# A two-layer graph network on one core: rounding paced by a signal of the gathers, one-hots compared in PSUM, chunks 1, 5, 9 and 13 unsplit

## The chip, the core and the metric

The kernel runs on one core of a Trainium2 chip. The metric is the device time of one execution in microseconds, from the median of several runs. The core has five engines that run side by side and meet only at semaphores: PE (TensorE, matrix products into PSUM), DVE (VectorE), ACT (ScalarE), POOL (GpSimd) and SP (SyncE, which here only issues transfers). POOL issues the gathers. DVE, ACT and PE can read and write PSUM as this kernel uses it; POOL works on SBUF.

## The reference

Two layers over a graph of 6250 nodes with 512 features and 100000 edges `src -> dst`, which arrive sorted by `dst`. Layer 0 sums the features of each node's neighbours, divides by their count, multiplies the node's own features and the mean by two 512 x 512 matrices, normalises, applies a relu and adds the input. Layer 1 normalises first, does the same kind of sum and product, a relu, and adds the residual. A layer norm follows each layer. Everything is float32.

```python
agg = jax.ops.segment_sum(x[s], d, num_segments=n)
cnt = jax.ops.segment_sum(jnp.ones(s.shape[0], x.dtype), d, num_segments=n)
agg = agg / jnp.maximum(cnt, 1.0)[:, None]
h = x @ w_self.T + agg @ w_neigh.T + bias
mu = jnp.mean(h, axis=-1, keepdims=True)
var = jnp.mean(jnp.square(h - mu), axis=-1, keepdims=True)
hn = (h - mu) * jax.lax.rsqrt(var + LN_EPS) * gamma + beta
return jax.nn.relu(hn)                       # layer 0
...
h = _layer_norm(node_feature, gamma, beta)   # layer 1
summed = jax.ops.segment_sum(h[src], dst, num_segments=n)
...
out = mean @ W_l.T + b_l + h @ W_r.T
out = jax.nn.relu(out)
return out + residual
...
x = _layernorm(x + _L0_gnn_ref(x, edge_index, ...), axis=-1)
x = _layernorm(x + _L1_gnn_ref(x, edge_index, ...), axis=-1)
```

## The kernel before

The nodes are cut into `NT` = 50 tiles of `PN` = 125. The edges of a tile are cut into `MAIN` = 16 chunks of 128 edges, and a 17th (`TAIL`), which only 8 of the 50 tiles need in each layer. Layer 0 runs over all tiles, then layer 1 does: 100 tiles and 1,608 gathers with 8 more for the tails. One tile's turn is called a period; its places c = 0 to 15 are the chunks.

A chunk goes through four engines:

- POOL issues `gather(t, c)` (L368), an indirect transfer that brings the 128 source rows, 512 features each, from HBM (`x` in layer 0, `h1` in layer 1) into slot c of `rows`. It first waits until the chunk of the tile before has left the slot: `s_low` for a split chunk, `s_used` for an unsplit one (L386 to L389).
- ACT rounds the rows to a shorter format that PE multiplies in one pass: `high[:, i % 8]` (L513), after it has waited for the landing `s_row[c]` and for a free one of eight slots.
- DVE subtracts to get the rest: `low = rows - high` (L696).
- PE sums the rows by destination node: it multiplies the chunk's one-hot matrix `hot[:, c]` with `high` and then with `low` into `psA` (L453, L454). In layer 0 a product with ones counts edges into `psC` (L442). For the chunks in `WHOLE`, which are 1, 4 and the tail, ACT and DVE do nothing and PE multiplies the float32 rows themselves (L457); each such product stands as two matmuls in the trace.

DVE makes the one-hots (L678) four chunks at a time at places 0, 4, 8 and 12: it compares `iota`, the numbers 0 to 127 in SBUF, with `key`, the edges' destinations less the tile's first node. `key` is made at the start of the period.

The rest of a tile is done one and two periods later, interleaved place by place on each engine (`dense_step`, `norm_step`, called in `period`): at place 0 PE transposes the tile's own features into `psX` (L474) and ACT copies them to `xT` at place 5 (L520); at 7 ACT scales the sum into `agg` (L524); at 9 PE transposes it into `psT` (L480), and ACT copies it to `aT` at 12 (L530); PE multiplies with the weights at places 6 to 9 and 12 to 15 (L462). DVE and ACT do the norms: in layer 0 `hb` (place 3, from psH), `hg` (4), `ha` (7), `u` (8), `hs` (9), `h1o` (15) on DVE; in layer 1 `ha` (7, from psH) and `u` (8). ACT's squares stand at places 5 (layer 0) and 10, `x1o` at 15. SP stores the results and loads the windows of `src` and `dst` and the tiles' own features.

Each engine's order is written by hand, and every engine works through its list in order. Layer 1 can't begin to gather before all of `h1` is stored.

Of the kernel before, what the change touches and what calls it, by code (L numbers as in the profile page):

```python
# [25 lines left out]
I32 = mybir.dt.int32  # L26
# [15 lines left out]
WHOLE = (1, 4, TAIL)  # L42
# [6 lines left out]
FAR = 1.0e6  # L49
DX = D + 2  # L50
# [3 lines left out]
C_THRC, C_BASE, C_DUMP = 640, 641, 641 + NT  # L54
# [4 lines left out]
def constants(np):  # L59
    c = np.zeros((128, C_ALL), np.float32)  # L60
    p = np.arange(128)
    c[:, C_ID:C_ID + 128] = np.eye(128)
    c[:, C_IOTA:C_IOTA + 128] = p
    thr = np.where(p < HI, PN * p, PN * (p - HI + 1))
    c[:, C_THR:C_THR + 128] = thr
    c[:, C_TRI:C_TRI + 128] = p[None, :] < p[:, None]
    c[:, C_ONE:C_ONE + 128] = 1.0
    c[:, C_THRC] = thr
    c[:, C_BASE:C_BASE + NT] = PN * np.arange(NT)
    c[:, C_DUMP] = N + p  # L70
    c[:, C_EPS] = EPS
    return c
# [45 lines left out]
def build(nc, x, src, dst, wT, vecs, consts, out, h1, x1, sums):  # L118
    with ExitStack() as ctx:
# [93 lines left out]
        psT = pb("psT", [128, KC, 128])  # L213
# [10 lines left out]
        s_used = sem("s_used")  # L224
# [114 lines left out]
        def _(pool):  # L339
# [6 lines left out]
            for L in range(2):  # L346
# [27 lines left out]
                for t in range(NT):  # L374
                    n = t + L * T
                    if L == 0:
                        pool.wait_ge(s_win[t % 2], 64 * (t // 2 + 1))
                    if n == 0:
                        pool.wait_ge(s_landed, 1)
                    tail = pool.value_load(tails[0:1, t:t + 1], min_val=0, max_val=1)  # L380
                    for c in range(MAIN):
                        if c == MAIN - 1:
                            wait(pool, s_used, n * MAIN)
                            with pool.If(tail):
                                gather(t, TAIL)
# [4 lines left out]
                        gather(t, c)  # L390

        @block.tensor
        def _(pe):
            pe.wait_ge(s_const, 16)
            pe.wait_ge(s_before, 1)
            pe.matmul(psT[:, 0, 0:1], before[:, :], ones[0:125, 0:1], start=True, stop=True).then_inc(s_pcount, 1)
            pe.wait_ge(s_falls, 1)
            pe.matmul(psT[0:1, 0, 0:1], falls[:, :], ones[0:125, 0:1], start=True, stop=True).then_inc(s_pfalls, 1)
# [7 lines left out]
            for L in range(2):  # L406
                with pe.If(flag):
                    with pe.Fori(0, GT) as g:
                        n = g + L * GT
                        pe.wait_ge(s_gf, n + 1)  # L410
                        pe.matmul(psT[0:125, 0, 0:125], gf[:, 0:1].to_broadcast([125, 125]), ident[0:125, 0:125],
# [6 lines left out]
                def visit(t, k, c):  # L418
# [6 lines left out]
                    pe.wait_ge(s_hot, n * GROUPS + c // GROUP + 1)  # L425
# [41 lines left out]
                def dense_step(t, k, j, c):  # L467

                    n = t + L * T
                    if c == C_OWNT:  # L470
                        pe.wait_ge(s_xs[k], 16 * (j + 1) if L == 0 else 16 * (NT // 2) + 32 * (j + 1))
                        wait(pe, s_xT, n)
                        for q in range(KC):
                            m = pe.transpose(psX[:, q, 0:PN], xs[0:PN, k, q * 128:(q + 1) * 128], ident[0:PN, 0:PN])  # L474
                        m.then_inc(s_xt, 1)
                    if c == C_MEANT:
                        pe.wait_ge(s_agg, n + 1)
                        wait(pe, s_aT, n)
                        for q in range(KC):
                            m = pe.transpose(psT[:, q, 0:PN], agg[0:PN, k, q * 128:(q + 1) * 128], ident[0:PN, 0:PN])  # L480
# [22 lines left out]
        def _(act):  # L503
# [3 lines left out]
            for L in range(2):  # L507
                def split(t, k, c):
# [67 lines left out]
        def _(v):  # L576
# [10 lines left out]
            v.wait_ge(s_const, 16)  # L587
            link(v.tensor_copy(ones2[:, :], ones[:, 0:2]))
# [5 lines left out]
            link(v.tensor_scalar(rowf[:, :], psT[:, 0, 0:1], 124.0, None, ALU.min))  # L594
# [16 lines left out]
            link(v.tensor_scalar(flags[:, 0:1], psT[0:1, 0, 0:1], 0.5, None, ALU.is_gt))  # L611
# [6 lines left out]
            v.tensor_scalar(base[:, :], cst[:, C_BASE:C_BASE + NT], far[:, 0:1], None, ALU.add).then_inc(s_base, 1)  # L618
# [12 lines left out]
            def general(L):  # L631
                v.memset(ext[:, :], 0.0).then_inc(s_extz, 1)
                with v.Fori(0, GT) as g:
# [4 lines left out]
                    v.tensor_scalar(same[:, :], psT[0:125, 0, 0:125], gf[:, 0:1], None, ALU.is_equal).then_inc(s_same, 1)  # L638
# [15 lines left out]
            for L in range(2):  # L654
# [17 lines left out]
                def one_hots(t, k, g):  # L672
# [5 lines left out]
                    v.tensor_tensor(hot[:, first:end, :], cst[:, None, C_IOTA:C_IOTA + 128].to_broadcast(shape),  # L678
# [114 lines left out]

                over_periods(v, period)
# [28 lines left out]
```

## Time and profile before

| | |
|---|---|
| median of 3 runs | 2292.48 us (2291.92 to 2295.51) |
| the profiled execution | 2300.73 us, its span 2298.9 us |
| granted TensorE clock, mean | 0.922 of 2.4 GHz |
| PE busy | 1915.4 us, 83% |
| POOL busy | 1713.5 us, 75% |
| DVE busy | 1515.7 us, 66% |
| ACT busy | 1234.5 us, 54% |
| gathers, share of the 16 DMA engines | 60.8% |
| other transfers, share | 12.1% |
| waits of DVE's `low` for ACT's `high` | 672.3 us |
| waits of ACT's `high` for landings | 711.8 us (367.5 and 344.3) |
| waits of POOL ahead of a gather | 543.5 us |

A busy engine is one that executes an instruction; POOL's busy time is that in which it issues gathers. In the tables of the next but one section, times are in us from the span's start unless marked ns; "idle before" is the idle time of the engine just before an instruction, and what stands behind the arrow is what ended it. "issue" is time in which the engine waited for nothing that the profile shows.

### The profile page before, as it was taken

The page shows a single profiled execution, that of the slowest core. Times are in us where ns is not written, and L with a number is a line of the kernel's source. Part 1 is how long each engine was busy: PE and PEld are TensorE (multiplying, and loading weights), DVE is VectorE, ACT ScalarE, POOL GpSimd, SP SyncE. Part 2 cuts the span into 40 slices and gives each one's busy share as a digit, 9 for nine tenths or more (in the row PEclk, how much of TensorE's full clock was granted, in tenths as well). Part 3 has the DMA queues.
Part 4 walks back from the last instruction along what each step waited for, and adds up shares of the span by engine and source line. Part 5 has one row for each costly group of instructions (what it writes and reads, how often), then busy time and mean ns, then how long its engine had stood idle before and what let it go on. Part 6 is the DMA issues. An engine that isn't in the chain of part 4 may idle for free.

```text
span 2298.9 us, 31172 instructions
## 1 busy us (share of the span) xinstructions
PE 1915.4 (83%) x6448; PEld 1111.3 (48%) x6449; DVE 1515.7 (66%) x3191; ACT 1234.5 (54%) x2402; POOL 1713.5 (75%) x1622
## 2 busy tenths in 40 slices
PE   3888888989988889889857888888888888888877
PEld 2555555555555545555523444444444544444443
DVE  4777777767777777767646665666666665665654
ACT  2555565545555555556535555555555555565554
POOL 4777777777777777777727777777777777777773
PEclk8999999898999999999979999999999999998988
DMA  5777777777777777777737777777777777777774
GB/s 202 239 227 216 214 238 223 210 221 218 225 220 216 213 231 224 229 218 223 230 114 210 225 238 228 229 240 236 223 244 235 232 233 238 228 231 233 236 232 127
DMA packets 199177, 508.68 MB, mean 221 GB/s; under 512 B 57521, under 2 KB 57521, under 8 KB 198762
## 3 DMA queue, kind: packets, MB, share of 16 engines
q0 software_dynamic: 129360, 424.14, 60.8%
q1 hardware_dynamic: 69786, 84.25, 12.1%
q14 instruction: 26, 0.21, 0.0%
q8 instruction: 5, 0.08, 0.0%
HBM read 469.86 MB, written 38.40 MB: 221 GB/s over the span
## 4 chain that ended last, share of the span: by engine, by line
DMA 30%; POOL 26%; PE 21%; issue 12%; ACT 5%; DVE 5%; POOLq 1%; ACTq 0%; DVEq 0%; SPq 0%
POOL rows L368 26%; DMA rows<-x,wsrc 15%; DMA rows<-h,wsrc 14%; PE psH L462 9%; PE psA L453 5%; PE psA L454 4%; ACT high L513 4%; DVE low L696 3%; ACT squares L535 1%; POOLq L380 1%; PE psT L480 1%; PE psA L457 1%; PE psA L439 1%; PE psC L442 1%; ACT xT L520 1%
## 5 line engine op out<-in xcount | busy, mean ns | idle before, releaser
L696 DVE TENSOR_TENSOR low<-rows,high 128x512 fp32r<-128x512 f32 x1400 | 940.6, 690 | 674.4 <-ACT high L513 672.3
L513 ACT ACTIVATE high<-rows 128x512 fp32r<-128x512 f32 x1400 | 834.7, 623 | 764.0 <-DMA rows<-x,wsrc 367.5
L368 POOL DMA_INDIRECT rows<-x,wsrc x808 | 884.2, 1094 | 259.6 <-issue 220.0
L368 POOL DMA_INDIRECT rows<-h,wsrc x808 | 827.5, 1024 | 284.0 <-issue 244.1
L453 PE MATMUL psA<-high,hot 128*125 128x512 f32 x1400 | 823.3, 588 | 175.6 <-DVE low L696 120.9
L454 PE MATMUL psA<-low,hot 128*125 128x512 f32 x1400 | 579.9, 414 | 0.0
L453 PEld LDWEIGHTS psA<-high,hot 128*125 128x125 f32 x1400 | 278.2, 199 | 528.4 <-issue 306.2
L442 PE MATMUL psC<-ones,hot 128*125 128x2 f32 x800 | 342.1, 428 | 145.9 <-DVE low L696 121.9
L462 PE MATMUL psH<-w,xT 128*125 128x512 f32 x800 | 440.7, 635 | 1.5 <-issue 1.5
L462 PE MATMUL psH<-w,aT 128*125 128x512 f32 x800 | 435.7, 629 | 0.0
L442 PEld LDWEIGHTS psC<-ones,hot 128*125 128x125 f32 x800 | 159.3, 199 | 360.2 <-DVE low L696 199.6
L454 PEld LDWEIGHTS psA<-low,hot 128*125 128x125 f32 x1400 | 280.6, 200 | 101.6 <-issue 93.1
L678 DVE TENSOR_TENSOR hot<-cst,key 128x512 fp32r<-128x512 f32 (+1 forms) x400 | 287.1, 718 | 12.9
L457 PE MATMUL psA<-rows,hot 128*125 128x512 f32 x400 | 225.0, 645 | 0.0
L462 PEld LDWEIGHTS psH<-w,aT 128*125 128x125 f32 x800 | 157.0, 196 | 44.9 <-issue 2.9
L462 PEld LDWEIGHTS psH<-w,xT 128*125 128x125 f32 x800 | 153.2, 202 | 36.5 <-issue 4.0
L535 ACT ACTIVATE squares<-u,nmean 125x512 f32<-125x512 f32 x100 | 72.2, 722 | 97.6 <-DVE nmean L684 97.6
L520 ACT ACTIVATE xT<-psX 128x500 f32<-128x500 f32 x100 | 58.3, 583 | 94.0 <-PE psX L474 93.9
L530 ACT ACTIVATE aT<-psT 128x500 f32<-128x500 f32 x100 | 58.4, 584 | 72.8 <-PE psT L480 72.0
L558 ACT ACTIVATE x1o<-u,shift,rstd 125x512 f32<-125x512 f32 x100 | 80.0, 800 | 1.0 <-DVE shift L760 1.0
L524 ACT ACTIVATE agg<-psA,rcnt 125x512 f32<-125x512 f32 x100 | 68.0, 680 | 13.7 <-DVE rcnt L714 13.5
L457 PEld LDWEIGHTS psA<-rows,hot 128*125 128x125 f32 x400 | 67.5, 201 | 7.1 <-DVE hot L678 0.9
(81 smaller groups left out, 871.3 us busy)
## 6 DMA issues: line engine op xcount, KB each, us to landing
rows<-x,wsrc POOLq DMA_INDIRECT x808, 5.3
rows<-h,wsrc POOLq DMA_INDIRECT x808, 5.6
xs<-x SPq DMA_DIRECT2D x50, 250.0 KB
x<-x1o SPq DMA_DIRECT2D x50, 250.0 KB
h<-h1o SPq DMA_DIRECT2D x50, 250.0 KB
xs<-h SPq DMA_DIRECT2D x50, 250.0 KB
xr<-x SPq DMA_DIRECT2D x50, 250.0 KB
out<-x1o SPq DMA_DIRECT2D x50, 250.0 KB
```

Of the source, the lines that this page charges most:

```text
L368: pool.indirect_dma_start(rows[:, c, :], None, table[L], bass.IndirectOffsetOnAxis(ap=wsrc[:, column:column + 1], axis=0)).then_inc(s_row[ ...
L442: pe.matmul(psC[0:PN, k, 0:2], hot[:, c, 0:PN], ones2[:, :], start=first, stop=last)
L453: pe.matmul(psA[0:PN, k, :], hot[:, c, 0:PN], high[:, b, :], start=first, stop=False)
L454: pe.matmul(psA[0:PN, k, :], hot[:, c, 0:PN], low[:, b, :], start=False, stop=last).then_inc(s_used, 1)
L457: pe.matmul(psA[0:PN, k, :], hot[:, c, 0:PN].bitcast(F32), rows[:, c, :], start=first, stop=last).then_inc(s_used, 1)
L462: m = pe.matmul(psH[0:PN, k, :], source[:, k, q, 0:PN], w[:, L, s, q, :], start=(s == 0 and q == 0), stop=(s == 1 and q == KC - 1))
L513: act.activation(high[:, i % PARTS, :], rows[:, c, :], ACT.Copy).then_inc(s_high, 1)
L520: act.activation(xT[:, k, :, 0:PN], psX[:, :, 0:PN], ACT.Copy).then_inc(s_xT, 1)
L535: act.activation(squares[0:PN, :], rows_sb, ACT.Square, bias=nmean[0:PN, b:b + 1], accum_out=spread[0:PN, b:b + 1]).then_inc(s_spread[b], 1)
L558: act.activation(x1o[0:PN, k, :], u[0:PN, :], ACT.Identity, bias=shift[0:PN, :], scale=rstd[0:PN, 1:2]).then_inc(s_x1, 1)
L678: v.tensor_tensor(hot[:, first:end, :], cst[:, None, C_IOTA:C_IOTA + 128].to_broadcast(shape), key[:, k, first:end, None].to_broadcast(sha ...
L696: v.tensor_tensor(low[:, i % PARTS, :], rows[:, c, :], high[:, i % PARTS, :].bitcast(F32), ALU.subtract).then_inc(s_low, 1)
```

## The change

Four things are changed.

- `s_desc`: every gather of a main chunk now also signals this semaphore from the engine, when it has been issued. ACT's rounding of chunk c of a tile waits, besides for landing and slot, until the gather five places later has signalled (`LAG` = 5; places past 15 are the next tile's). Five memsets behind each layer's last gather give the signals that the last five chunks wait for.
- The one-hots compare with `psI`, a copy of `iota` in PSUM. To have its bank free, `psT` is gone, and both transposes use `psX`.
- One-hots are made at places 13 (for the next tile), 1, 5 and 9, the keys of the next tile at place 12 (`HOT_AT`, `KEY_AT`).
- `WHOLE` is 1, 5, 9, 13 and the tail: 12 chunks of a tile are split, 4 are not.

The diff, cut to its core:

```diff
-WHOLE = (1, 4, TAIL)
+WHOLE = (1, 5, 9, 13, TAIL)
...
+LAG = 5
+HOT_AT = (13, 1, 5, 9)
+KEY_AT = 12
...
+        spare = sb("spare", [125, 2 * LAG], I32)
...
-        psT = pb("psT", [128, KC, 128])
+        psI = pb("psI", [128, KC, 128])
...
                 def gather(t, c):
                     column = t * CH + c
                     pool.indirect_dma_start(rows[:, c, :], None, table[L],
-                                            bass.IndirectOffsetOnAxis(ap=wsrc[:, column:column + 1], axis=0)).then_inc(s_row[c], 16)
+                                            bass.IndirectOffsetOnAxis(ap=wsrc[:, column:column + 1], axis=0),
+                                            engine_sem=s_desc if c < MAIN else None).then_inc(s_row[c], 16)
...
+                for q in range(LAG):
+                    pool.memset(spare[:, L * LAG + q:L * LAG + q + 1], 0).then_inc(s_desc, 1)
...
-                    pe.wait_ge(s_hot, n * GROUPS + c // GROUP + 1)
+                    pe.wait_ge(s_hot, n * GROUPS + L + c // GROUP + 1)
...
                         wait(pe, s_xT, n)
+                        wait(pe, s_aT, n)
...
                         pe.wait_ge(s_agg, n + 1)
-                        wait(pe, s_aT, n)
+                        pe.wait_ge(s_xT, n + 1)
                         for q in range(KC):
-                            m = pe.transpose(psT[:, q, 0:PN], agg[0:PN, k, q * 128:(q + 1) * 128], ident[0:PN, 0:PN])
+                            m = pe.transpose(psX[:, q, 0:PN], agg[0:PN, k, q * 128:(q + 1) * 128], ident[0:PN, 0:PN])
...
                     wait(act, s_used, last_in_slot(n, i))
+                    act.wait_ge(s_desc, n * MAIN + L * LAG + c + 1 + LAG)
                     act.activation(high[:, i % PARTS, :], rows[:, c, :], ACT.Copy).then_inc(s_high, 1)
...
+            v.tensor_copy(psI[:, 0, :], iota).then_inc(s_iota, 1)
...
-                    v.tensor_tensor(hot[:, first:end, :], cst[:, None, C_IOTA:C_IOTA + 128].to_broadcast(shape),
+                    v.tensor_tensor(hot[:, first:end, :], psI[:, 0:1, :].to_broadcast(shape),
                                     key[:, k, first:end, None].to_broadcast(shape), ALU.is_equal).then_inc(s_hot, 1)
...
-                    if chunks:
-                        keys(t, k, j)
                     for c in range(MAIN):
                         if chunks:
-                            if c % GROUP == 0:
-                                one_hots(t, k, c // GROUP)
+                            if c == KEY_AT:
+                                keys(t + 1, 1 - k, j + k)
+                            if c in HOT_AT:
+                                g = HOT_AT.index(c)
+                                one_hots(t + (g == 0), k if g else 1 - k, g)
                             if c in SPLIT:
                                 split(t, k, c)
...
+                v.wait_ge(s_iota, 1)
+                keys(0, 0, 0)
+                one_hots(0, 0, 0)
                 over_periods(v, period)
```

## Rows read from the trace of the kernel before

**Rows 1.** Timeline of POOL: start us, length us, operation, [idle before <- releaser]

```profile
0.73 0.10 POOL L340 MEMSET dall<- 125x1 int32 x1 [0.29 <-POOLq L814]
24.55 0.94 POOL L368 DMA_INDIRECT rows<-x,wsrc  x1 [13.63 <-issue]
...
33.30 0.95 POOL L368 DMA_INDIRECT rows<-x,wsrc  x1 [0.30 <-issue]
...
1153.52 1.13 POOL L368 DMA_INDIRECT rows<-x,wsrc  x1 [0.30 <-issue]
1192.71 0.95 POOL L368 DMA_INDIRECT rows<-h,wsrc  x1 [38.06 <-issue]
...
2265.16 0.95 POOL L368 DMA_INDIRECT rows<-h,wsrc  x1 [0.30 <-issue]
```

**Rows 2.** Groups by line and shape: busy us, mean ns | idle before us

```profile
L696 DVE TENSOR_TENSOR low<-rows,high 128x512 fp32r<-128x512 f32 x1400 | 940.6, 690 | 674.4 <-ACT high L513 672.3
L368 POOL DMA_INDIRECT rows<-x,wsrc x808 | 884.2, 1094 | 259.6 <-issue 220.0 <-DVE low L696 25.0 <-PE psA L454 14.6
...
L368 POOL DMA_INDIRECT rows<-h,wsrc x808 | 827.5, 1024 | 284.0 <-issue 244.1 <-DVE low L696 30.5 <-PE psA L454 9.4
...
L741 DVE TENSOR_TENSOR ha<-psH,vec 125x512 f32<-125x512 f32 x50 | 34.2, 683 | 7.7 <-PE psH L462 7.7
```

**Rows 3.** Timeline of DVE and POOL from 636.8 us (layer 0)

```profile
636.82 1.28 DVE L696 TENSOR_TENSOR low<-rows,high 128x512 fp32r<-128x512 f32 x2
...
637.78 1.15 POOL L368 DMA_INDIRECT rows<-x,wsrc  x1 [0.30 <-PE psA L454]
...
638.97 0.75 DVE L774 SCALAR_TENSOR_TENSOR h1o<-hs,scale,vec 125x512 f32<-125x512 f32 x1
639.23 1.31 POOL L368 DMA_INDIRECT rows<-x,wsrc  x1 [0.31 <-issue]
```

**Rows 4.** Timeline of DVE and POOL at 508 us, an operation on PSUM

```profile
507.95 0.68 DVE L725 CUSTOM_DVE_ANT_0 hb<-psH,vec 125x512 f32<-125x512 f32 x1
508.34 0.94 POOL L368 DMA_INDIRECT rows<-x,wsrc  x1 [0.30 <-DVE low L696]
```

**Rows 5.** Timeline of DVE and POOL from 610.0 us

```profile
610.03 2.16 POOL L368 DMA_INDIRECT rows<-x,wsrc  x1 [0.30 <-issue]
...
610.69 0.68 DVE L747 SCALAR_TENSOR_TENSOR u<-ha,xs 125x512 f32<-125x512 f32 x1
```

**Rows 6.** PE in layer 0: timeline, and last the group of transposes

```profile
601.50 1.10 PE L457 MATMUL psA<-rows,hot 128*125 128x512 f32 x2
...
617.47 0.17 PE L442 MATMUL psC<-ones,hot 128*125 128x2 f32 x1
...
618.05 0.17 PE L442 MATMUL psC<-ones,hot 128*125 128x2 f32 x1
...
618.62 1.02 PE L462 MATMUL psH<-w,aT 128*125 128x512 f32 x2
...
620.06 1.02 PE L462 MATMUL psH<-w,aT 128*125 128x512 f32 x2
...
L480 PE MATMUL psT<-cst,agg 125*128 125x125 f32 x400 | 59.1, 269 | 0.0
```

**Rows 7.** A window of layer 0: us, busy us by engine, PEclk, DMA share, GB/s

```profile
50.00:1150.00 1100.00, 964.72 (x3522) 585.57 (x3521) 800.40 (x1782) 607.66 (x1255) 860.77 (x786) 0.93 0.74 223
```

**Rows 8.** Transfers by issue: count, median us to landing

```profile
rows<-x,wsrc POOLq DMA_INDIRECT x808, 5.3
```

**Rows 9.** Timeline of ACT and DVE from 604.8 us (layer 0)

```profile
604.80 0.63 ACT L513 ACTIVATE high<-rows 128x512 fp32r<-128x512 f32 x1 [7.89 <-DMA rows<-x,wsrc]
...
605.46 0.69 DVE L696 TENSOR_TENSOR low<-rows,high 128x512 fp32r<-128x512 f32 x1 [4.56 <-ACT high L513]
...
605.81 0.71 ACT L535 ACTIVATE squares<-hb,nmean 125x512 f32<-125x512 f32 x1
...
606.84 1.13 ACT L513 ACTIVATE high<-rows 128x512 fp32r<-128x512 f32 x2
```

More of the change, by code:

```diff
@@ L68, in constants @@
     c[:, C_THRC] = thr
-    c[:, C_BASE:C_BASE + NT] = PN * np.arange(NT)
+    c[:, C_BASE:C_BASE + NT + 1] = PN * np.arange(NT + 1)
     c[:, C_DUMP] = N + p
@@ L395, in _ @@
             pe.wait_ge(s_before, 1)
-            pe.matmul(psT[:, 0, 0:1], before[:, :], ones[0:125, 0:1], start=True, stop=True).then_inc(s_pcount, 1)
+            pe.matmul(psX[:, 0, 0:1], before[:, :], ones[0:125, 0:1], start=True, stop=True).then_inc(s_pcount, 1)
             pe.wait_ge(s_falls, 1)
-            pe.matmul(psT[0:1, 0, 0:1], falls[:, :], ones[0:125, 0:1], start=True, stop=True).then_inc(s_pfalls, 1)
+            pe.matmul(psX[0:1, 0, 0:1], falls[:, :], ones[0:125, 0:1], start=True, stop=True).then_inc(s_pfalls, 1)
             pe.wait_ge(s_startc, 1)
@@ L410, in _ @@
                         pe.wait_ge(s_gf, n + 1)
-                        pe.matmul(psT[0:125, 0, 0:125], gf[:, 0:1].to_broadcast([125, 125]), ident[0:125, 0:125],
+                        pe.matmul(psX[0:125, 0, 0:125], gf[:, 0:1].to_broadcast([125, 125]), ident[0:125, 0:125],
                                   start=True, stop=True).then_inc(s_gd, 1)
@@ L529, in dense_step @@
                         act.wait_ge(s_at, n + 1)
-                        act.activation(aT[:, k, :, 0:PN], psT[:, :, 0:PN], ACT.Copy).then_inc(s_aT, 1)
+                        act.activation(aT[:, k, :, 0:PN], psX[:, :, 0:PN], ACT.Copy).then_inc(s_aT, 1)
                 def deviation(n, b, rows_sb):
@@ L593, in _ @@
             v.wait_ge(s_pcount, 1)
-            link(v.tensor_scalar(rowf[:, :], psT[:, 0, 0:1], 124.0, None, ALU.min))
+            link(v.tensor_scalar(rowf[:, :], psX[:, 0, 0:1], 124.0, None, ALU.min))
             v.tensor_copy(rowi[:, :], rowf[:, :]).then_inc(s_rowi, 1)
@@ L610, in _ @@
             v.wait_ge(s_pfalls, 1)
-            link(v.tensor_scalar(flags[:, 0:1], psT[0:1, 0, 0:1], 0.5, None, ALU.is_gt))
+            link(v.tensor_scalar(flags[:, 0:1], psX[0:1, 0, 0:1], 0.5, None, ALU.is_gt))
             link(v.tensor_scalar(flags[:, 1:2], longest[:, :], CAP + 0.5, None, ALU.is_gt))
@@ L637, in general @@
                     v.wait_ge(s_gd, n + 1)
-                    v.tensor_scalar(same[:, :], psT[0:125, 0, 0:125], gf[:, 0:1], None, ALU.is_equal).then_inc(s_same, 1)
+                    v.tensor_scalar(same[:, :], psX[0:125, 0, 0:125], gf[:, 0:1], None, ALU.is_equal).then_inc(s_same, 1)
                     v.wait_ge(s_same, n + 1)
@@ L662, in keys @@
                 def keys(t, k, j):
-                    n = t + L * T
+                    n = t + L * (T + 1)
                     if L == 0:
                         v.wait_ge(s_win[k], 64 * (j + 1))
-                    wait(v, s_hot, (n - 1) * GROUPS)
+                    wait(v, s_hot, L * (T * GROUPS + 1) + (0 if isinstance(t, int) and t == 0 else (t - 1) * GROUPS))
                     v.tensor_tensor(key[:, k, :], wdst[:, bass.ds(t * CH, CH)],
```

8 lines of the change are left out of this document (4 added, 4 removed).

## The prediction

> **What bounds the kernel now.** I read the busy shares first (table above): no engine is full by them, PE shows 83% and POOL 75%. Then the waits. PE, ACT and DVE wait for one another and for landings; POOL alone waits for nobody. Its gathers stand one behind the other: seven steps after the first, at 24.55 us, the eighth starts at 33.30 us, so 1.25 us a gather, made of 0.945 us busy and 0.305 us in which the engine takes the next instruction [rows 1]. Outside the start, the turn of the layers and the end I found no larger gap in POOL's rows. So the span is a sum along POOL: 24.55 us to the first gather, 1130.1 us for the 808 of layer 0, 38.06 us for the turn, 1073.4 us for the 808 of layer 1, and 32.8 us from the last gather's end to the end of 2298.9 us [rows 1].
>
> At 1.250 us each, 808 gathers would take 1009.7 us (less the last gap). Layer 0 has **120 us** over that and layer 1 **64 us**, which is the same as the means of 1094 and 1024 ns against 945 [rows 2]. What makes a gather longer: DVE. The gather at 637.78 us takes 1.15 us; the `low` operations in front of it end at 638.10 us, and 638.10 + 0.82 is the gather's end. The next one takes 1.31 us and ends 0.82 us after `h1o` ends at 639.72 us [rows 3]. Counting all 1,616 gathers, every one over 0.97 us ends 0.82 us (within 60 ns) after a DVE operation with both tensors in SBUF ended. The rule I read out: if such an operation runs when a gather starts, the gather does its first part only after the operation's end; one that starts 5 ns or more after the gather doesn't hold it, and one that ends within 0.13 us after the gather's start costs nothing. Where an operation with one tensor in PSUM lies across the gather's start, the gather is not held: `hb`, reading psH, runs from 507.95 to 508.63 us, and the gather that starts at 508.34 us takes 0.94 us [rows 4]; this holds for all 28 such cases, against 43 short ones among 623 with SBUF tensors. Sometimes a chain on DVE isn't let go between its operations: at 610.03 us a gather takes 2.16 us, and it is the end of `u` at 611.37 us, behind `hot` and `low`, that lets it go [rows 5]; most chains do let it go.
>
> By holder, the 119 us in layer 0 are `low` 49.5 (193 gathers), `u` 36.5 (27, nearly all the chain of rows 5), `h1o` 9.0, `hot` 8.7, `hs` 7.4, `hg` 4.9, `ha` 2.8; the 62 us in layer 1 are `low` 52.3 (249 gathers) and `hot` 10.3 (47). These counts are mine over all gather rows, of which [rows 1, 3, 5] are examples.
>
> **The change, part by part.**
> One-hots against PSUM. 400 operations no longer hold gathers: 8.7 + 10.3 = 19 us, and the chain `hot`, `low`, `u` loses its head. `hot` also moves to the places without a split. On DVE itself an operation that reads PSUM costs the same: `ha` from psH 683 ns against 690 for `low` [rows 2].
>
> Chunks 5, 9, 13 unsplit instead of 4. 12 lows a tile remain of 14, so random hits fall by a seventh: 7 + 7.5 us. PE pays: in a stream a split chunk of layer 0 takes 0.58 us (from psC at 617.47 to psC at 618.05), an unsplit pair of matmuls 1.10 us, and a split chunk with a product 1.44 us (from 618.62 to 620.06), so a product costs 0.86 us [rows 6]. With 1.05 us for a whole chunk and 0.15 us for a transpose (59.1 us for 400 [rows 6]), layer 0 asks PE for 14 x 0.58 + 2 x 1.05 + 8 x 0.86 + 8 x 0.15 = 18.3 us a tile now and 19.3 us after, at full clock. POOL's floor is 16 x 1.25 = 20.0 us. The granted clock was 0.93 [rows 7], which makes 19.3 about 20.7. That lies beside POOL as long as POOL needs more than 20.7 us a tile. In layer 1 psC is absent and PE has more room.
>
> The gate on ACT. The rounding of chunk c waits until the gather of c+5 has been issued: 5 x 1.25 + 0.95 = 7.2 us after gather c started. Landing took 5.3 us in layer 0 in the median [rows 8], so mostly the row is there and the gate is what ACT waits for. Queued behind the waiting `high` are ACT's copies and squares, and behind it through `low` all of DVE and PE: each chunk's visit comes some 2 us later than now. Rows come free 16 gathers after, 20 us, and `low` is done about 8.6 us after its gather began, so POOL doesn't get a wait from this; nor from the eight slots of `high`, by the same pace. What it buys is a phase. Take 0 as the end of the gather that signals, and 0.06 us for the signal (an estimate, twice the 0.03 us from ACT's end at 605.43 to DVE's start at 605.46 [rows 9]). `high` runs from 0.06 to 0.69, `low` from 0.71 to 1.40. The next gathers start at 0.305 and 1.555. So `low` lies in the middle: it starts 0.4 us after one start and ends 0.15 us before the other (0.28 us before it would cost). Undisturbed lows then cost nothing, where now they cost 102 us.
>
> What is late next: work behind a `low`. `hg`, `ha`, `u`, `hs`, `h1o` have both tensors in SBUF and last 0.70 to 0.75 us. Right behind a `low` they would start at about 1.35, across the start at 1.555, and end at 2.05 to 2.1, which costs 2.07 - 1.68 = 0.4 us each. That isn't random any more. I walked one tile:
> - Layer 1: `u` at place 8 costs 0.43 us. ACT has squares with two small operations behind `high` at place 10, 1.03 us from 605.81 to 606.84 [rows 9], so `high` and `low` of 11 come about 0.65 us late and cost 0.31 us. Sum 0.74 us.
> - Layer 0: `hb` (PSUM) pushes `low` of place 4, 0.06; `ha` 0.42; `u` 0.27 since it slips after the gather ahead was late; `hs` 0.37; `hg` and `h1o` just miss a start, and I take a quarter of 0.66 for them, 0.17. Sum about 1.3 us.
> - Late landings in both: if one in six of 12 chunks lands behind its gate, 2 lows are out of phase, each hits with (0.69 - 0.13)/1.25 = 0.45 and then costs 0.28 us: 0.25 us a tile, rounded up to 0.3 in layer 0 for its wider spread, 0.2 in layer 1.
> So 1.6 us x 50 = 80 us in layer 0 for 120 now, 0.94 us x 50 = 47 us in layer 1 for 64 now: 127 us for 184.
>
> The signal's own cost in each gather isn't in the trace. Below: nothing. Above: the 0.10 us of a whole small POOL instruction, the memset at 0.73 us [rows 1], would be 160 us; I take nothing, as the gap of 0.305 us already holds what the sequencer does between gathers [rows 1].
>
> psX for both transposes: their copies lie five places apart, on ACT both, so no new wait. psI's copy of 128 columns at the start and ten memsets behind the last gathers: under 1 us together. Keys and first one-hots a few places early: DVE work of the same size. The turn and the end stay 38 and 33 us.
>
> **Sum.** 2298.9 - 57 = 2242 us of span. The median of the runs shown, 2292.48, lies 6.4 us under the profiled span, so 2236 us.
>
> **The rivals.**
> (B) The phase does all that it can: following operations fall behind starts too, and 60 us of excess remain: 2236 - 67 = 2169 us. For it: `hg` and `h1o` nearly do so in my walk. Against: `u` behind `low` at 1.35.
> (C) The change doesn't do what it says, since landings come later than the gate as the gathers get denser and ACT follows landings as now. Then hits stay random: 184 - 19 - 14.5 - 29 (the chain without its head) = 121 us, 2230 us. That it is so near the forecast says that in my sum the gate gives nothing net: it frees lows and sets the others on the starts.
> (D) Slower: the signal arrives late. `low` ends at 1.40, and costs from 1.68 on: from 0.28 us of further delay each of the 1,200 lows holds a gather. At 0.45 us it is 0.17 us each, 204 us in place of some 50: 2390 us; at 0.6 us over 2500. A signal 0.4 us early (at a place within the gather) would put `low` across the other start, at like price. For it: the trace has no signal of this kind. Against: nothing.
> (E) Slower: signalling lengthens each gather by 0.05 to 0.10 us, 80 to 160 us: 2316 to 2396 us.
> (F) PE becomes the bound in layer 0: with a clock of 0.86 in place of 0.93, 19.3 us become 22.4 a tile against 21.6, 40 us: about 2276 us; it decides below a clock of 0.89. Against: a PE with more work and an even supply has fewer idle stretches, and the 0.93 holds with DVE idle for 4.56 us ahead of a single `low`, with nothing for PE to do meanwhile [rows 7, 9].
> (G) No gain: `low` isn't what holds gathers, and a third thing, in step with both, delays the issue; then the excess stays and the time is 2292 us. For it: nothing but that two things in step can be taken for one. Against: 580 of 623 held, 0 of 28 with a PSUM tensor. The Trainium skill (SBUF — State Buffer, Who interferes with whom) holds both sides of this: it says that `tensor_tensor` with two SBUF inputs contends with a GpSimd instruction that reads SBUF, and infers that issuing DMAs, which needs writes, isn't stalled by it. By that last part this rival would be the forecast, at 2292 us. The trace disagrees with that part by the 580 of 623, and agrees with the first [rows 3, 4].
>
> **How the numbers follow.** Forecast 0.45; B 0.15; C 0.12; D 0.12; E 0.08; F 0.05; G 0.01; 0.02 for what I don't see. Predicted 2236 us. The forecast's own range, from the unknown share of late landings and of held operations, is 2200 to 2275. The whole range is 2160 to 2320: it leaves out D, the upper half of E, and less than 0.05 under B. About 0.2% (4.6 us) is what can be told from no change. Faster: the forecast, B, C and most of F, 0.75. Same: G and the edges of F and of what I do not see, 0.03. Slower: D, E and the rest, 0.22.
>
> **What would show it.** Gathers of 0.95 us with gaps of 0.30 beside lows that start 0.7 us after a gather's end; no gather held by `hot`; `u`, `ha`, `hs` as the main holders; DVE's `low` waits named after ACT, and ACT's after POOL. I am wrong if POOL's unhindered gather or gap has grown, if most gathers are held by `low`, or if POOL waits for PE.

## The result, and the profile after

The changed kernel takes **2179.93 us** in the median (2176.0 to 2180.98, 4 runs), against 2292.25 us for the kernel before beside it; the ratio is 0.9504, with a 95% interval of 0.9487 to 0.952. Its profiled span is 2179.1 us, 119.8 us less than before. The forecast was 2236 us: the way was right, and the gain was twice the 56 us that I had given. The time lies outside the forecast's own range of 2200 to 2275 us, though inside the whole range, near rival B.

The sum along POOL can be made again. Timeline of POOL in the changed kernel, at the start, the turn of the layers and the end:

```profile
24.24 0.95 POOL L372 DMA_INDIRECT rows<-x,wsrc  x1 [13.54 <-issue]
...
1075.80 0.95 POOL L372 DMA_INDIRECT rows<-x,wsrc  x1 [0.31 <-issue]
1076.74 0.23 POOL L397 MEMSET spare<- 125x1 int32 x5
1114.09 0.94 POOL L372 DMA_INDIRECT rows<-h,wsrc  x1 [37.12 <-issue]
...
2147.88 0.95 POOL L372 DMA_INDIRECT rows<-h,wsrc  x1 [0.30 <-issue]
2148.82 0.23 POOL L397 MEMSET spare<- 125x1 int32 x5
```

24.2 us to the first gather, 1052.5 us for layer 0, 37.3 us for the turn, 1034.7 us for layer 1 and 30.3 us behind. The floor of 1009.7 us a layer is as before, so the excess is now 43 us in layer 0 and 25 us in layer 1, **68 us in place of 184** [rows 1]. That is 116 of the 119.8 us; the turn and the end give 3 more. The groups by line and shape (busy us, mean ns | idle before us) say the same:

```profile
L706 DVE TENSOR_TENSOR low<-rows,high 128x512 fp32r<-128x512 f32 x1200 | 828.8, 692 | 697.8 <-ACT high L522 689.6
L372 POOL DMA_INDIRECT rows<-x,wsrc x808 | 806.6, 998 | 259.4 <-issue 187.8 <-DVE low L706 62.2 <-PE psA L461 7.9
L372 POOL DMA_INDIRECT rows<-h,wsrc x808 | 788.9, 976 | 283.0 <-issue 164.5 <-DVE low L706 89.3 <-PE psA L464 27.1
...
L688 DVE TENSOR_TENSOR hot<-psI,key 128x512 fp32r<-128x512 f32 x302 | 205.8, 681 | 0.1
```

A gather takes 998 and 976 ns in the mean, for 1094 and 1024 before [rows 2]. An unheld gather takes 0.946 us, as before. The idle time before the gathers is 259.4 and 283.0 us, for 259.6 and 284.0 us: the signal costs POOL nothing, and POOL still waits for nobody. (The 808 gathers of a layer are 800 and 8 for the tails, 1,616 in all.) What ends a gap of 0.30 us is named `low` more often; the gap is no longer for it.

Here is the phase, in layer 1 (timeline of ACT, DVE and POOL):

```profile
1699.97 0.95 POOL L372 DMA_INDIRECT rows<-h,wsrc  x1 [0.30 <-issue]
1700.95 0.63 ACT L522 ACTIVATE high<-rows 128x512 fp32r<-128x512 f32 x1 [1.14 <-DMA rows<-h,wsrc]
1701.22 0.95 POOL L372 DMA_INDIRECT rows<-h,wsrc  x1 [0.30 <-issue]
1701.61 0.69 DVE L706 TENSOR_TENSOR low<-rows,high 128x512 fp32r<-128x512 f32 x1 [1.00 <-ACT high L522]
1702.20 0.63 ACT L522 ACTIVATE high<-rows 128x512 fp32r<-128x512 f32 x1 [0.62 <-DMA rows<-h,wsrc]
1702.47 0.95 POOL L372 DMA_INDIRECT rows<-h,wsrc  x1 [0.30 <-issue]
```

The gather ends at 1700.92, `high` starts 0.03 us later, `low` 0.69 us after the gather's end, and it ends at 1702.30, 0.17 us ahead of the next start at 1702.47. The forecast had `low` from 0.71 to 1.40; it is 0.69 to 1.38. The profile names the landing as what ACT waited for; ACT starts 0.03 us behind the gather's end here, so it was the signal, and the profile shows none for it. Over all rows, 421 and 451 of the 600 `high` of the two layers start within 0.1 us after a gather's end; before, it was 52 and 47 of 700.

The granted clock of PE rises. Windows of the two layers (us, busy us by engine, PEclk, DMA share, GB/s):

```profile
50.00:1095.00 1045.00, 971.94 (x3591) 561.02 (x3592) 768.81 (x1714) 584.76 (x1179) 787.18 (x793) 0.99 0.78 237
1150.00:2130.00 980.00, 870.40 (x2659) 440.89 (x2660) 589.96 (x1134) 529.85 (x945) 747.01 (x765) 1.00 0.79 241
```

0.99 and 1.00 of 2.4 GHz, for 0.93 in layer 0 [rows 7] and in layer 1. The experiments below tell whether the clock is a part of the gain.

By holder, counted over all gathers as in the prediction (us, and number of gathers held):

| | before, L0 | after, L0 | before, L1 | after, L1 |
|---|---|---|---|---|
| `low` | 49.5 (193) | 22.7 (84) | 52.3 (249) | 9.5 (35) |
| `hot` | 8.7 (48) | 0 | 10.3 (47) | 0 |
| `u` | 36.5 (27) | 2.0 (11) | 0 | 14.8 (47) |
| `hs` | 7.4 (31) | 8.5 (24) | | |
| `ha` | 2.8 (15) | 7.7 (22) | not held | not held |
| `hg` | 4.9 (19) | 0.9 (4) | | |
| `h1o` | 9.0 (28) | 0 | | |

An empty place is an operation that layer 1 doesn't have. The 27 gathers that `u` held before were mostly those of 1.7 to 2.9 us behind a chain of operations, as in [rows 5]. No gather of the changed kernel takes over 1.65 us. Neither does one below without the gate (`e1_no_gate`), with one-hots from SBUF (`e3_onehots_sbuf`) or with chunks 1 and 4 unsplit (`e4_whole_1_4`), while `e2_gate_alone`, which keeps the old places, has nine, for 16.7 us. So it is the new places of the one-hots that end these chains, and neither the gate nor the PSUM operand is needed for it as long as the other is there.

### The profile page after: what moved, and what is told of

Its sections match the earlier page's. It is cut to its first block, busy times and chain, and to the rows that moved or that the text cites. A ratio compares the mean times of both kernels' runs of the same rounds, so it can differ in the third digit from the quotient of the medians.

```text
span 2179.1 us, 31513 instructions
## 1 busy us (share of the span) xinstructions
PE 1913.8 (88%) x6448; PEld 1037.5 (48%) x6449; DVE 1422.1 (65%) x2996; ACT 1158.2 (53%) x2202; POOL 1597.8 (73%) x1632
## 4 chain that ended last, share of the span: by engine, by line
POOL 24%; DMA 23%; PE 15%; issue 14%; DVE 12%; ACT 10%; POOLq 1%; ACTq 0%; DVEq 0%; SPq 0%
POOL rows L372 24%; DMA rows<-x,wsrc 12%; DVE low L706 10%; DMA rows<-h,wsrc 10%; ACT high L522 9%; PE psH L469 6%; PE psA L460 3%; PE psA L464 3%; PE psA L461 2%; POOLq L385 1%; DVE ha L751 1%; PE psA L446 1%; DMA xr<-x 1%; ACT squares L544 0%; PE psC L449 0%
## 5 line engine op out<-in xcount | busy, mean ns | idle before, releaser
L706 DVE TENSOR_TENSOR low<-rows,high 128x512 fp32r<-128x512 f32 x1200 | 828.8, 692 | 697.8 <-ACT high L522 689.6
L522 ACT ACTIVATE high<-rows 128x512 fp32r<-128x512 f32 x1200 | 754.9, 630 | 966.8 <-DMA rows<-h,wsrc 476.4
L372 POOL DMA_INDIRECT rows<-x,wsrc x808 | 806.6, 998 | 259.4 <-issue 187.8
L372 POOL DMA_INDIRECT rows<-h,wsrc x808 | 788.9, 976 | 283.0 <-issue 164.5
L460 PE MATMUL psA<-high,hot 128*125 128x512 f32 x1200 | 656.6, 547 | 126.9 <-DVE low L706 107.9
L461 PE MATMUL psA<-low,hot 128*125 128x512 f32 x1200 | 478.4, 399 | 0.0
L460 PEld LDWEIGHTS psA<-high,hot 128*125 128x125 f32 x1200 | 225.4, 188 | 450.5 <-DVE low L706 254.6
L464 PE MATMUL psA<-rows,hot 128*125 128x512 f32 x800 | 428.8, 618 | 0.0
L688 DVE TENSOR_TENSOR hot<-psI,key 128x512 fp32r<-128x512 f32 (+1 forms) x402 | 288.2, 717 | 0.1
L461 PEld LDWEIGHTS psA<-low,hot 128*125 128x125 f32 x1200 | 228.5, 190 | 53.2 <-issue 47.0
L464 PEld LDWEIGHTS psA<-rows,hot 128*125 128x125 f32 x800 | 131.6, 190 | 78.7 <-issue 71.1
```

The costliest lines, as they stand in the source:

```text
L372: pool.indirect_dma_start(rows[:, c, :], None, table[L], bass.IndirectOffsetOnAxis(ap=wsrc[:, column:column + 1], axis=0), engine_sem=s_de ...
L460: pe.matmul(psA[0:PN, k, :], hot[:, c, 0:PN], high[:, b, :], start=first, stop=False)
L461: pe.matmul(psA[0:PN, k, :], hot[:, c, 0:PN], low[:, b, :], start=False, stop=last).then_inc(s_used, 1)
L464: pe.matmul(psA[0:PN, k, :], hot[:, c, 0:PN].bitcast(F32), rows[:, c, :], start=first, stop=last).then_inc(s_used, 1)
L688: v.tensor_tensor(hot[:, first:end, :], psI[:, 0:1, :].to_broadcast(shape), key[:, k, first:end, None].to_broadcast(shape), ALU.is_equal). ...
L706: v.tensor_tensor(low[:, i % PARTS, :], rows[:, c, :], high[:, i % PARTS, :].bitcast(F32), ALU.subtract).then_inc(s_low, 1)
```

## The experiments

Theory: POOL's gathers are the bound, an operation of DVE with both tensors in SBUF that runs at a gather's start holds it to its end, and the change gains by placing these operations between starts. Rivals: the order, the PSUM one-hots and the unsplit chunks do it and the gate is idle; or what counts is how late work is, not its phase. The holders of each run are counted in the same way.

A ratio below is to the kernel before, run beside that experiment: it took 2287.96 us beside the first four, 2290.59 us beside `e5` to `e8` and 2299.59 us beside `e9` to `e11`. A difference "over the changed kernel" is between medians of different sets and can be off by some us: by the ratios, 70 us are 74, 42 are 46, and 30 are 35.

**The gate taken out.** `e1_no_gate`:

```diff
-                    act.wait_ge(s_desc, n * MAIN + L * LAG + c + 1 + LAG)
```

> The changed kernel without ACT's wait for the gather's signal; the signals themselves stay. Theory (the gate's phase is what gives): `high` follows the landings again, `low` spreads over all phases, and its holds come back at 0.05 to 0.06 us a low: 1200 lows give some 65 us in place of the 32 us of now, `hs`, `ha`, `u` about as before; 2215 to 2235 us. Rival (one-hots in PSUM, their places and four unsplit chunks do it): 2180 to 2190 us, and the gate is idle.

2250.04 us, ratio 0.9825 (0.9778 to 0.9872). The gate is worth 70 us of the 112. Groups by line and shape:

```profile
L372 POOL DMA_INDIRECT rows<-x,wsrc x808 | 852.5, 1055 | 259.5 <-issue 212.9 <-DVE low L705 25.0 <-PE psA L461 13.1
...
L372 POOL DMA_INDIRECT rows<-h,wsrc x808 | 815.5, 1009 | 283.5 <-issue 210.7 <-DVE low L705 43.3 <-PE psA L461 26.2
```

`low` holds 60.4 us in layer 0 and 49.3 in layer 1, 110 us for 32 with the gate. The rival (2180 to 2190 us) is out, and the gate gives more than the 35 to 55 us I expected. Only 54 and 45 of 600 `high` now start within 0.1 us after a gather's end, for 421 and 451 with the gate. The granted clock is lower again, 0.95 and 0.97:

```profile
50.00:1120.00 1070.00, 972.78 (x3525) 574.19 (x3524) 748.05 (x1688) 571.66 (x1161) 830.51 (x787) 0.95 0.77 230
1180.00:2200.00 1020.00, 866.20 (x2684) 469.04 (x2683) 582.31 (x1144) 528.16 (x952) 783.60 (x777) 0.97 0.77 234
```

**The gate alone.** `e2_gate_alone`, on the kernel before:

```diff
-                                            bass.IndirectOffsetOnAxis(ap=wsrc[:, column:column + 1], axis=0)).then_inc(s_row[c], 16)
+                                            bass.IndirectOffsetOnAxis(ap=wsrc[:, column:column + 1], axis=0),
+                                            engine_sem=s_desc if c < MAIN else None).then_inc(s_row[c], 16)
...
+                    act.wait_ge(s_desc, n * MAIN + L * LAG + c + 1 + LAG)
```

> The kernel before with the signal, the five memsets a layer and ACT's wait, nothing else. Theory: lows fall into their phase and cost little (102 us less some 20), but a one-hot in SBUF that stands behind a `low` starts at 1.31 us after a gather's end and lies across the next start; four a tile at 0.3 us each are up to 125 us in place of 19. So the gate alone brings little or harms: 2270 to 2320 us. Rival (the gate is worth the same wherever it stands): 2292 less the 45 us or so that the gate is worth in the changed kernel, 2245 us.

2270.83 us, ratio 0.9916 (0.9886 to 0.9946). The gate is worth 17 us here and 70 us in the changed kernel. Groups by line and shape:

```profile
L370 POOL DMA_INDIRECT rows<-x,wsrc x808 | 864.9, 1070 | 259.7 <-issue 167.3 <-DVE low L702 81.7 <-PE psA L459 10.7
L370 POOL DMA_INDIRECT rows<-h,wsrc x808 | 832.2, 1030 | 283.1 <-issue 152.6 <-DVE low L702 117.9 <-PE psA L459 12.5
```

`low` goes from 102 to 54 us, `hot` from 19 to 82 us (189 gathers). What the phase takes from `low` it gives to the one-hots behind it. The layer 1 mean is even longer than the 1024 ns of [rows 2]. (The profiled execution is the slowest of the seven, 2282.53 us, so its holds, 168 us, are on the high side.) Its mean granted clock is 0.976, for 0.922 in the profile before: the gate alone raises the clock, and the time falls by under 1%.

**One-hots from SBUF.** `e3_onehots_sbuf`, the changed kernel but for the one operand:

```diff
-                    v.tensor_tensor(hot[:, first:end, :], psI[:, 0:1, :].to_broadcast(shape),
+                    v.tensor_tensor(hot[:, first:end, :], cst[:, None, C_IOTA:C_IOTA + 128].to_broadcast(shape),
```

> The changed kernel with the one-hots comparing with `iota` in SBUF, at the same places. Theory: in phase a one-hot behind a `low` holds the gather that starts at 1.55 for 0.3 us, 400 of them up to 120 us: 2260 to 2300 us, and `hot` is the main holder. Rival (a one-hot costs what it cost before, 19 us in all): 2195 to 2200 us.

2222.05 us, ratio 0.9707 (0.9662 to 0.9753): 42 us over the changed kernel, of which `hot` holds 59 (13.1 in layer 0, 46.3 in layer 1, 168 gathers), less some that others hold no more. The size lies between the two forecasts, the sign and the holder are the theory's. A gather that `hot` holds, in the timeline of layer 1:

```profile
1708.49 0.69 DVE L706 TENSOR_TENSOR low<-rows,high 128x512 fp32r<-128x512 f32 x1 [0.56 <-ACT high L522]
1709.10 0.68 DVE L688 TENSOR_TENSOR hot<-cst,key 128x512 fp32r<-128x512 f32 x1
1709.35 1.25 POOL L372 DMA_INDIRECT rows<-h,wsrc  x1 [0.30 <-DVE low L706]
```

`hot` ends at 1709.78, the gather 0.82 us later at 1710.60. And one that is not held, since `hot` starts only 0.02 us before the gather; it is `hot` that gets longer, 0.74 us for 0.68:

```profile
1704.31 0.74 DVE L688 TENSOR_TENSOR hot<-cst,key 128x512 fp32r<-128x512 f32 x1
1704.33 0.94 POOL L372 DMA_INDIRECT rows<-h,wsrc  x1 [0.30 <-issue]
```

**Chunks 1 and 4 unsplit.** `e4_whole_1_4`:

```diff
-WHOLE = (1, 5, 9, 13, TAIL)
+WHOLE = (1, 4, TAIL)
```

> The changed kernel with chunks 1 and 4 unsplit, as before, so 14 lows a tile. Theory: places 5, 9 and 13 now have a one-hot and a `low`; the `low` starts where the one-hot ends, 1.9 us after the gather's end, which is 0.67 us after the next end and free. PE has 1 us a tile less to do, which is no bound. 2180 to 2195 us. Rival (unsplitting is what gives room): the displaced lows hit starts, over 2205 us.

2210.43 us, ratio 0.9658 (0.9613 to 0.9703): 30 us over the changed kernel. Here the rival was right in its time. `low` holds 38.2 and 20.7 us, for 22.7 and 9.5. Counted by place, it is not the number of lows: those of 5 and 13, each behind a one-hot, hold 12 gathers in all for 2.1 us, as the walk had it. That of 9 holds 15.0 us in layer 1 (48 gathers) and 10.3 us in layer 0; and in layer 0 that of 6 holds 17.3 us, for 4.7. In front of place 9 stands `u`, as the timeline of layer 1 shows:

```profile
1714.08 1.26 POOL L372 DMA_INDIRECT rows<-h,wsrc  x1 [0.30 <-DVE low L706]
1714.66 0.82 DVE L688 TENSOR_TENSOR hot<-psI,key 128x640 fp32r<-128x640 f32 x1
1715.40 0.68 DVE L706 TENSOR_TENSOR low<-rows,high 128x512 fp32r<-128x512 f32 x1
1715.64 1.25 POOL L372 DMA_INDIRECT rows<-h,wsrc  x1 [0.30 <-issue]
```

`u` holds the first gather, the one-hot of 9 comes behind it, and so `low` starts at 1715.40 and lies across the start at 1715.64. With chunk 9 unsplit there is no such `low`.

**A short delay ahead of every `high`.** `e5_late_small`; the tile `idle` is read by nobody:

```diff
+                    act.activation(idle[:, i % PARTS, 0:8], rows[:, c, 0:8], ACT.Copy)
                     act.activation(high[:, i % PARTS, :], rows[:, c, :], ACT.Copy).then_inc(s_high, 1)
```

> The changed kernel with a rounding of 8 columns of the same rows to a tile that nobody reads, ahead of every `high` on ACT, 0.15 to 0.2 us each. In the changed kernel an undisturbed `low` starts 0.67 us after a gather's end and ends at 1.36; holding begins at 1.68. Theory (phase): the lows end at about 1.55 and still cost nothing, so the time stays within 1% of the changed kernel, 2175 to 2200 us. Rival (what counts is how late ACT and DVE are, not where in the gather's step): 1200 x 0.2 us spread over the chain, over 2210 us.

2187.11 us, ratio 0.9546 (0.9514 to 0.9578), 7 us over the changed kernel. The median start of `low` moves from 0.70 to 0.79 us after a gather's end.

**A long delay.** `e6_late_large`, the same with 450 columns:

> The same with 450 columns, about 0.55 us each, so that an undisturbed `low` would run from 1.2 to 1.9 us after a gather's end. Theory (phase): each of them holds the gather that starts at 1.55 for about 0.2 us, and the undisturbed ones are some 900: 150 to 200 us more, 2330 to 2380 us. Rival (late work has slack behind it, phase is no matter): under 2230 us.

2335.86 us, ratio 1.0195 (1.0161 to 1.023): 156 us over the changed kernel, and slower than the kernel before. `low` holds 784 gathers for 209.7 us. Timeline of layer 1:

```profile
1705.58 0.95 POOL L373 DMA_INDIRECT rows<-h,wsrc  x1 [0.30 <-issue]
...
1706.44 0.69 DVE L708 TENSOR_TENSOR low<-rows,high 128x512 fp32r<-128x512 f32 x1 [1.31 <-ACT high L524]
...
1706.83 1.12 POOL L373 DMA_INDIRECT rows<-h,wsrc  x1 [0.30 <-issue]
...
1707.69 0.69 DVE L708 TENSOR_TENSOR low<-rows,high 128x512 fp32r<-128x512 f32 x1 [0.56 <-ACT high L524]
```

`low` ends at 1707.13, 0.30 us after the gather's start at 1706.83, and that gather takes 1.12 us, to 1707.95. The median start of `low` is now 1.16 us after a gather's end, 0.46 us later than in the changed kernel. Lateness by itself doesn't do this: in `e8_lag6` below every chunk's signal comes 1.25 us later, nearly three times that delay, and the kernel is faster. What counts is the place in the gather's step. The clock doesn't make the time either: it is 0.981 in the mean here, for 0.986 in the changed kernel. Of rival D the run shows that a signal less than half a microsecond late turns the gain into a loss, but not D's size: 784 of the 1,200 lows hold, where D had all of them and 2390 us.

**Four, six, seven places.** `e7_lag4`, `e8_lag6` and `e11_lag7` change one number:

```diff
-LAG = 5
+LAG = 4
```

> The changed kernel with the signal of the gather four places later, 5.95 us after the gather's start in place of 7.2. Median landings are 5.5 and 6.1 us. Theory: in about half of the chunks the landing is now the last to come, those lows are at random phases, and half of the gate's worth goes (70 us by the kernel without the gate): 2205 to 2225 us. Rival (any gate of this kind makes the phase, the number is no matter): 2180 us.

2199.39 us, ratio 0.9597 (0.9572 to 0.9622), 20 us over five places, less than the 25 to 45 us expected. 336 and 293 of 600 `high` still start within 0.1 us after a gather's end. `low` holds 45 us, for 32.

> The changed kernel with the signal of the gather six places later, 8.45 us after the gather's start. Theory: the last of the late landings fall behind the gate, so part of the 32 us that `low` still holds goes, and nothing else waits for a row: 2160 to 2178 us. Rival (the later rows cost a wait elsewhere, POOL for slots or PE at the tile's end): over 2185 us.

2164.73 us, ratio 0.9449 (0.9424 to 0.9474), 15 us under five places; `low` holds 3.9 us in layer 0 and nothing in layer 1. `ha` and `hs` now hold 16.5 and 14.6 us in layer 0: with the lows in phase, 46 and 44 of the 50 of each hold a gather. 556 and 524 of 600 `high` start within 0.1 us after a gather's end.

> The changed kernel with the signal seven places later, 9.7 us after the gather's start. Theory: six places hold 3.9 us of `low` in layer 0 and none in layer 1, so nothing is left to gain: 2160 to 2168 us, as with six. Rival (the lag has a cost of its own that six places do not show yet): over 2175 us.

2171.25 us, ratio 0.9437 (0.9408 to 0.9466). By ratio that is the same as six places, though the time is above the 2160 to 2168 us expected, as the kernel before took 9 us more beside it; its holds are 53 us for 50. Beyond six there is nothing to gain.

**`u` one place later.** `e9_u_at_9` puts it behind the one-hot of the unsplit chunk 9:

```diff
-C_HB, C_HG, C_DEV0, C_HA, C_U, C_HS, C_DEV1, C_SHIFT, C_X1, C_H1 = 3, 4, 5, 7, 8, 9, 10, 12, 15, 15
+C_HB, C_HG, C_DEV0, C_HA, C_U, C_HS, C_DEV1, C_SHIFT, C_X1, C_H1 = 3, 4, 5, 7, 9, 9, 10, 12, 15, 15
```

> The changed kernel with `u` at place 9, behind the one-hot of an unsplit chunk, in place of 8, behind a `low`. Theory: `u` starts about 1.95 us after a gather's end, which is 0.7 us after the next one's, and holds nothing: the 14.8 us of layer 1 go; in layer 0 `u` held 2 us only and what `hs` does behind it is not clear, 0 to 10 us either way. 2155 to 2175 us. Rival (holds of `u` are slack elsewhere): 2180 us.

2156.07 us, ratio 0.9378 (0.9353 to 0.9403). The timeline of layer 1:

```profile
1693.28 0.69 DVE L706 TENSOR_TENSOR low<-rows,high 128x512 fp32r<-128x512 f32 x1
1693.89 0.82 DVE L688 TENSOR_TENSOR hot<-psI,key 128x640 fp32r<-128x640 f32 x1
1694.13 0.95 POOL L372 DMA_INDIRECT rows<-h,wsrc  x1 [0.30 <-DVE low L706]
1694.62 0.68 DVE L757 SCALAR_TENSOR_TENSOR u<-ha,xr 125x512 f32<-125x512 f32 x1
...
1695.38 0.95 POOL L372 DMA_INDIRECT rows<-h,wsrc  x1 [0.30 <-issue]
```

The one-hot, with one operand in PSUM, lies across the start at 1694.13 and costs nothing; `u` fits between the starts. The 14.8 us of `u` go, and 8 of the 9.5 us of `low` of layer 1 with them, which is more than the 15 us expected. Why the lows go too isn't shown: most of it is the `low` of place 0 (23 gathers held, now 5), far from `u`, and the rows of layer 1 also landed sooner in this run, in 4.5 us for 6.1.

**Both.** `e10_lag6_u9`:

> The signal six places later and `u` at place 9 together. Theory: both gains add, as they are of different operations: 2165 - 15 = 2150 us, less some 10 us if `hs` behind `u` slips off the start as well. Rival (one of the two gives the other back): 2160 to 2165 us.

**2152.6 us**, ratio 0.936 (0.9335 to 0.9384): the best version, though its interval overlaps that of `e9_u_at_9`. In layer 1 the groups are at the floor:

```profile
L372 POOL DMA_INDIRECT rows<-x,wsrc x808 | 802.4, 993 | 259.4 <-issue 126.3 <-DVE low L706 114.5 <-PE psA L461 16.1
L372 POOL DMA_INDIRECT rows<-h,wsrc x808 | 764.5, 946 | 283.1 <-DVE low L706 164.2 <-issue 113.4 <-PE psA L461 3.7
```

946 ns is an unheld gather. The gains don't add fully: in `e9_u_at_9` only 1.5 us of `low` were left in layer 1 for the sixth place to take, and in layer 0 the sixth place gives to `ha` and `hs` what it takes from `low`. What is left is in layer 0, 37 us, of which `hs` and `ha` hold 33.

## Why the prediction was right and wrong

**The bound, the cost of a hold and the sum's frame were right.** Every held gather, in each of the runs, ends 0.82 us (within 0.06) after its holder, and no holder had a tensor in PSUM. The frame of start, layers, turn and end closes in both traces.

**One-hots in PSUM: right.** No gather was held by `hot`, though 168 of them start while a one-hot runs that ends over 0.16 us later. A one-hot takes 681 ns, for this before:

```profile
L678 DVE TENSOR_TENSOR hot<-cst,key 128x512 fp32r<-128x512 f32 x300 | 206.7, 689 | 12.9
```

The 100 larger ones, over five chunks, take 825 ns for 804. `e3_onehots_sbuf` prices the operand at 42 us within the phase, where I had 19 us and the chain's head; the chain went without it, as said above.

**The gate's phase: right.** I wrote that `low` would run from 0.71 to 1.40; it runs from 0.69 to 1.38. "Undisturbed lows then cost nothing" holds.

**The step that failed is the walk through a tile.** It put 127 us of excess where 65 to 68 us are, and two thirds of the miss are the operations of layer 0 that it set on a start in every tile. For the lows it had 0.36 us a tile in layer 0 and 0.51 in layer 1, 43 us; they are 32 us. For `hg`, `ha`, `u`, `hs` and `h1o` it had 61 us in layer 0 and 21.5 in layer 1; they are 19 and 15. The estimate that one row in six lands behind its gate was good: 112 and 88 of 600 `high` start over 0.1 us after a gather's end with ACT idle before them. The terms that failed, the largest last:
- "`high` and `low` of 11 come about 0.65 us late and cost 0.31 us", 15 us. In layer 1 they hold no gather at all. The rows:

```profile
1711.27 0.63 ACT L522 ACTIVATE high<-rows 128x512 fp32r<-128x512 f32 x1 [2.18 <-DMA rows<-h,wsrc]
1711.54 0.94 POOL L372 DMA_INDIRECT rows<-h,wsrc  x1 [0.31 <-issue]
1711.80 0.71 ACT L544 ACTIVATE squares<-u,nmean 125x512 f32<-125x512 f32 x1
...
1712.84 0.61 ACT L522 ACTIVATE high<-rows 128x512 fp32r<-128x512 f32 x1
1713.48 0.69 DVE L706 TENSOR_TENSOR low<-rows,high 128x512 fp32r<-128x512 f32 x1 [0.86 <-ACT high L522]
...
1714.04 0.96 POOL L372 DMA_INDIRECT rows<-h,wsrc  x1 [0.30 <-issue]
```

The signalling gather ends at 1712.48 and `high` starts at 1712.84, 0.36 us behind it in place of 0.65. The prediction's own rows give less than it took: `high` to 0.69 and 1.03 us of squares bring the next `high` to 1.72, 0.41 us behind its usual 1.31. The rest is overlap: `squares` starts 0.53 us after `high` although `high` takes 0.63, so a walk that sets one record's end as the next one's start comes out late. `low` then ends at 1714.17, 0.13 us after the gather's start, just where I had put the edge.
- "`u` at place 8 costs 0.43 us" in layer 1, 21.5 us: it costs 0.31 us, 14.8 us, mostly for the same overlap. Its start is 0.25 us before the gather's:

```profile
1709.73 0.69 DVE L757 SCALAR_TENSOR_TENSOR u<-ha,xr 125x512 f32<-125x512 f32 x1
...
1709.98 1.26 POOL L372 DMA_INDIRECT rows<-h,wsrc  x1 [0.30 <-DVE low L706]
```

- "`ha` 0.42; `u` 0.27; `hs` 0.37; `hg` and `h1o` ... 0.17" in layer 0, 61 us: they are 7.7, 2.0, 8.5 and 0.9, 19 us. This is the largest, 42 us. I had said of them "That isn't random any more"; with five places it still is in layer 0: `ha` and `hs` hold in 22 and 24 of 50 tiles. With six places, where only 21 and 26 of 600 `high` are late in that way, both are in phase and hold 46 and 44 times, at 0.36 and 0.33 us, near my 0.42 and 0.37. `u` comes late enough to end 0.08 us after the next start, and `h1o` starts too shortly before a gather to hold it, in the timeline of layer 0:

```profile
609.56 0.68 DVE L757 SCALAR_TENSOR_TENSOR u<-ha,xs 125x512 f32<-125x512 f32 x1
610.16 0.95 POOL L372 DMA_INDIRECT rows<-x,wsrc  x1 [0.30 <-issue]
...
617.96 0.79 DVE L784 SCALAR_TENSOR_TENSOR h1o<-hs,scale,vec 125x512 f32<-125x512 f32 x1
618.02 0.95 POOL L372 DMA_INDIRECT rows<-x,wsrc  x1 [0.30 <-DVE low L706]
```

**What the gate is worth: wrong.** Under rival C I concluded that "the gate gives nothing net". It gives 70 us. C's 2230 us were too low by 20: without the gate `low` holds more than before (110 us with 1,200 lows, for 102 us with 1,400). I had counted on hits falling in proportion to the number of lows, which they didn't; why was not tried.

**A sign of being wrong came true by count.** I had written that I am wrong "if most gathers are held by `low`". Of the 227 held, `low` holds 119, and 32 of the 66 us.

**Unsplit chunks: half.** PE bore them, as said: its busy time is 1913.8 us for 1915.4. But I priced their gain at 14.5 us by their number; it is 30 us, and 25 us of holds are those of one `low`, that of chunk 9 behind `u` and its one-hot (`e4_whole_1_4`).

**The rivals.** B (2169 us) was nearest: it said that the operations behind lows fall behind starts too, with 60 us of excess. In layer 1 `u` doesn't: it holds 47 gathers. That a late signal costs, D's mechanism, was shown by the two delays. E is ruled out by the idle rows, F by a clock that rose. G is ruled out by `e3_onehots_sbuf`, where only one operand of DVE changes and `hot` holds 168 gathers for none; `e6_late_large` moves ACT's `high` too, but in the rows of layer 1 above a `high` runs across the starts at 1701.22 and 1702.47, and these gathers take 0.95 us.

The Trainium skill (SBUF — State Buffer, Who interferes with whom) infers that `tensor_tensor` leaves the issue of DMAs alone. These runs disagree: in `e6_late_large` `low`, a `tensor_tensor` with both inputs in SBUF, holds 784 of 1,616 indirect gathers. The same section of the Trainium skill has it that an instruction with at most one SBUF input doesn't contend with GpSimd, outside of certain fast modes. These runs agree: `e3_onehots_sbuf` measures what the second SBUF input costs, at 42 us.

**Open.** PSUM one-hots and unsplit chunks were not tried each without the gate; together, with the new places, they bring 38 us (2287.96 to 2250.04, measured side by side). The clock isn't what gives the time: it is up in `e2_gate_alone` (0.976, 2270.83 us) and `e6_late_large` (0.981, 2335.86 us) as well. That it is an even supply of chunks that lifts it is argued, not shown.

## What to carry to other kernels

Where GpSimd's issue of indirect transfers is the bound, look at what VectorE runs at the moment each issue starts: an operation with two SBUF tensors that runs there costs what is left of it, here less 0.13 us. Give one of its tensors a place in PSUM, or pace the producer by the issue's own signal so that such operations fall between starts; do both, since the pacing alone moves the next operation onto the start (17 us alone, 70 us with the rest). Where landings come late, the phase is lost: count the share of the producer's starts that follow the signal, and give the signal one place more if it is low (15 us here). In a walk through a timeline take starts from starts: records of one engine overlap, by about 0.08 us here, and 0.1 us a step is enough to turn a hit into a miss.

## What the runs showed of the hardware

- A DVE operation with two SBUF tensors that starts just before a gather's recorded start doesn't hold it. Where the edge lies depends on the operation: over all runs, `low`, `hot` and `u` hold every gather whose start they precede by 0.05 us or more and outlast by over 0.15, and few that they precede by less than 0.04; `hg`, `ha`, `hs` and `h1o`, which read a third tensor, hold none when they precede it by under 0.08 us and all from 0.09. In the trace before, too, every gather that stayed short with such an operation across its start is of this kind. DVE gives way instead: `h1o` above takes 0.79 us, and `hg`, which meets the start in most tiles of layer 0, has a mean of 781 ns, for 747 in the kernel before.

```profile
L740 DVE SCALAR_TENSOR_TENSOR hg<-hb,nmean,vec 125x512 f32<-125x512 f32 x50 | 39.0, 781 | 0.1
L730 DVE SCALAR_TENSOR_TENSOR hg<-hb,nmean,vec 125x512 f32<-125x512 f32 x50 | 37.4, 747 | 0.1
```

- `high` starts 0.03 us after the recorded end of the gather that signals, and the signal costs POOL no time.
- How soon rows land varied from run to run by more than the change itself: 5.3 and 5.6 us in the median before, 5.5 and 6.1 us in the changed kernel, and 5.5 and 3.8 us in `e10_lag6_u9`, whose gathers are the fastest.
